# Packed columns copied tile by tile ahead of the centring products, and one image's turns moved into the next block

## The diff under test

Copies `x_un` into a new tile `x_tile`, in which the 128 columns of each tile lie side by side. POOL copies two thirds of the rows while the last row of windows is still worked on, ACT and DVE the two ends once packing is done. The centring products and the transposes read `x_tile`. The tail's products, square and sum go first.

The turns of image 0 leave `window_attention`. They stand in `token_attention` with those of image 1, as 12 chunks in one list (image, side, chunk, bank): three ahead of job 0, the others behind jobs 0, 1, 2, 4 and 5. DVE copies them all out but one. The f16 high part of image 1 is made by DVE in that block instead of by ACT in the first. Column sums start at job 6 instead of 4. `parts0` moves to memory that both blocks share.

```diff
@@ window_attention
+        def tile_columns(eng_copy, q0, q1, done):
+            src = x_un[:].rearrange("p i j -> p (i j)")[:, HT * q0:HT * q1].rearrange("p (q t) -> p t q", t=HT)
+            eng_copy(x_tile[:, :, q0:q1], src).then_inc(done, 1)
+
+        Q_FIRST = SHIFT * HW // HT
+        Q_TWO = (SHIFT + 2 * WIN) * HW // HT
+        Q_THREE = (SHIFT + 3 * WIN) * HW // HT
...
+            pool.wait_ge(packed, 2)
+            tile_columns(pool.tensor_copy, Q_FIRST, Q_TWO, tiled_first)
+            pool.wait_ge(packed, 4)
+            pool.wait_ge(tiled_first, 1)
+            tile_columns(pool.tensor_copy, Q_TWO, Q_THREE, tiled_first)
...
-            pe.wait_ge(packed, 13)
+            pe.wait_ge(packed, 10)
+            pe.wait_ge(packed_dve, 3)
...
-            for k, (t0, t1) in enumerate(TC):
-                for t in range(t0, t1):
-                    end = pe.matmul(t_banks[k][:, (t - t0) * 128:(t - t0 + 1) * 128], flat[:, t:HFULL:HT], centre[:], start=True, stop=True)
-                end.then_inc(un_mm, 1)
             for m, at in ((centre, 0), (ident, IMAGES * C)):
...
+            pe.wait_ge(tiled_first, 2)
+            pe.wait_ge(tiled, 2)
+            for k, (t0, t1) in enumerate(TC):
+                for t in range(t0, t1):
+                    end = pe.matmul(t_banks[k][:, (t - t0) * 128:(t - t0 + 1) * 128], x_tile[:, t, :], centre[:], start=True, stop=True)
+                end.then_inc(un_mm, 1)
             for k, (t0, t1) in enumerate(TC):
                 for t in range(t0, t1):
-                    end = pe.transpose(part_banks[1][k][:, (t - t0) * 128:(t - t0 + 1) * 128], flat[:, t:HFULL:HT], ident)
+                    end = pe.transpose(part_banks[1][k][:, (t - t0) * 128:(t - t0 + 1) * 128], x_tile[:, t, :], ident)
...
-            pe.wait_ge(hi_done, 2)
             pe.wait_ge(lo_done, 1)
-            for k, (t0, t1) in enumerate(PC):
-                for side in range(2):
...
-                    end.then_inc(part_mm, 1)
+            idle_products(pe, ps_o[:], ident16, 1)
...
+            act.wait_ge(packed, 10)
+            act.wait_ge(packed_dve, 3)
+            tile_columns(act.copy, 0, Q_FIRST, tiled)
...
-            act.copy(parts[1][:, :, 0, :], un[:, 1]).then_inc(hi_done, 1)
-            for k, side in ACT_PARTS:
-                act.wait_ge(part_mm, 2 * k + side + 1)
-                act.copy(*part_out(k, side)).then_inc(part_ev, 1)
...
+            dve.wait_ge(packed_dve, 3)
+            dve.wait_ge(packed, 10)
+            tile_columns(dve.tensor_copy, Q_THREE, 128, tiled)
...
-            for k, side in DVE_PARTS:
-                dve.wait_ge(part_mm, 2 * k + side + 1)
-                dve.tensor_copy(*part_out(k, side)).then_inc(part_ev, 1)
@@ token_attention
+        TURNED = [(0, 0, 0, 6), (0, 1, 0, 7), (0, 1, 1, 3), (0, 1, 2, 6), (0, 1, 3, 7), (0, 0, 1, 6), (0, 0, 2, 7), (0, 0, 3, 6),
+                  (1, 0, 0, 7), (1, 0, 1, 6), (1, 0, 2, 7), (1, 0, 3, 6)]
+        BY_ACT = 1
+        IMAGE_1 = 8
...
+            def turn_chunk(at):
+                i, side, k, bank = TURNED[at]
+                if at == IMAGE_1:
+                    pe.wait_ge(parts_in, 2)
+                same = [j for j in range(at) if TURNED[j][3] == bank]
+                if same:
+                    wait_out(pe, same[-1])
                 t0, t1 = PC[k]
                 for t in range(t0, t1):
                     m = rows_of(t)
...
+                    end = pe.transpose(psum[:, bank].bitcast(F16)[0:3 * C, (t - t0) * 128:(t - t0) * 128 + m],
+                                       parts[i][0:m, t, side:side + 3, :].rearrange("p a c -> p (a c)"), ident16[0:m, 0:m])
+                end.then_inc(turn_mm, 1)
+
+            turns_behind = {0: (3, 4), 1: (5,), 2: (6, 7), 4: (8, 9), 5: (10, 11)}
+            for at in range(3):
+                turn_chunk(at)
+            for at in range(3):
+                wait_out(pe, at)
             pe.wait_ge(const, 3)
...
                 run(j)
-                if 1 <= j <= 3:
-                    for k in ((0, 1), (2,), (3,))[j - 1]:
-                        turn_left(k)
-                if j == 4:
-                    pe.wait_ge(left1_ev, len(PC))
+                for at in turns_behind.get(j, ()):
+                    turn_chunk(at)
+                if j == 0:
+                    wait_out(pe, 4)
+
+                if j == 5:
+                    wait_out(pe, len(TURNED) - 1)
...
-                    if JOB["s", i, s] <= j - 2 and j >= (4, NS + 5)[i]:
+                    if JOB["s", i, s] <= j - 2 and j >= (6, NS + 5)[i]:
...
+            act.wait_ge(turn_mm, BY_ACT + 1)
+            act.copy(*turned_chunk(BY_ACT)).then_inc(turn_act, 1)
...
+            for at in range(IMAGE_1):
+                if at != BY_ACT:
+                    chunk_out(at)
+            dve.tensor_copy(parts1[:, :, 0, :], un[:, 1]).then_inc(hi1_in, 1)
+            dve.wait_ge(hi1_in, 1)
             dve.tensor_tensor(parts1[:, :, 1, :], un[:, 1], parts1[:, :, 0, :], ALU.subtract).then_inc(parts_in, 1)
             dve.tensor_copy(parts1[:, :, 2, :], parts1[:, :, 0, :]).then_inc(parts_in, 1)
...
-            for k, (t0, t1) in enumerate(PC):
-                dve.wait_ge(left1_mm, k + 1)
-                n0, n1 = 128 * t0, min(128 * t1, N)
-                dve.tensor_copy(left[1][0:3 * C, n0:n1], turn_bank(k)[:, 0:n1 - n0]).then_inc(left1_ev, 1)
+            for at in range(IMAGE_1, len(TURNED)):
+                chunk_out(at)
```

More of the change, by code:

```diff
@@ L155, in window_attention @@
         x_un = sb("a_x_un", [128, HROWS, HW])
+        x_tile = sb("a_x_tile", [128, HT, 128])
         stats = sb("a_stats", [128, XG, 6])
@@ L180, in window_attention @@
         sq = sb("a_sq", [128, HT * 4 * C + IMAGES * C])
-        parts = [sb("a_parts0", [128, TILES, 4, C], F16), res["parts1"]]
+        parts0 = res["parts0"]
         ssq, length, scale = (sb(f"a_tok{i}", [128, IMAGES * TILES]) for i in range(3))
@@ L212, in window_attention @@
         hi_done, hi_copy, lo_done = sem("a_hi"), sem("a_hi_copy"), sem("a_lo")
-        part_mm, part_ev = sem("a_part_mm"), sem("a_part_ev")
+        tiled, tiled_first, packed_dve = sem("a_tiled"), sem("a_tiled_first"), sem("a_packed_dve")
         block = ctx.enter_context(nc.Block())
@@ L439, in _ @@
                 idle_products(pe, ps_o[:], ident16, count)
-            for i in range(IMAGES):
-                pe.wait_ge(unit_done, i + 1)
-                idle_products(pe, ps_o[:], ident16, 4)
-            pe.wait_ge(hi_done, 2)
+            pe.wait_ge(unit_done, 1)
+            idle_products(pe, ps_o[:], ident16, 4)
+            pe.wait_ge(unit_done, 2)
+            idle_products(pe, ps_o[:], ident16, 4)
             pe.wait_ge(lo_done, 1)
-            for k, (t0, t1) in enumerate(PC):
-                for side in range(2):
[L449 to L457, removed]
-                    end.then_inc(part_mm, 1)
[L460 to L466, removed]
+            idle_products(pe, ps_o[:], ident16, 1)
         @block.scalar
@@ L572, in _ @@
             act.copy(x_un[IMAGES * C:, 0:SHIFT, 0:SHIFT], x_res[0:IMAGES * C, HROWS - SHIFT:HROWS, HW - SHIFT:HW]).then_inc(packed, 1)
+            act.wait_ge(packed, 10)
+            act.wait_ge(packed_dve, 3)
+            tile_columns(act.copy, 0, Q_FIRST, tiled)
             act.wait_ge(zeroed, 8)
+            act.wait_ge(un_mm, 1)
+            act.activation(sq[0:TAIL, HT * 4 * C:], tail_bank[0:TAIL, 0:IMAGES * C], ACT.Square).then_inc(ln_a, 1)
+            act.copy(t_tm[0:TAIL, :, TILES - 1, :], tail_bank[0:TAIL, IMAGES * C:2 * IMAGES * C].rearrange("p (b c) -> p b c", c=C)).then_inc(tt_act, 1)
             for k in range(len(TC)):
-                act.wait_ge(un_mm, k + 1)
+                act.wait_ge(un_mm, k + 2)
                 act.activation(sq[:, 4 * C * 4 * k:4 * C * 4 * (k + 1)], t_banks[k], ACT.Square).then_inc(ln_a, 1)
-            act.wait_ge(un_mm, len(TC) + 1)
-            act.activation(sq[0:TAIL, HT * 4 * C:], tail_bank[0:TAIL, 0:IMAGES * C], ACT.Square).then_inc(ln_a, 1)
             def columns_out(k):
@@ L587, in columns_out @@
                 end.then_inc(tt_act, 1)
-            act.copy(t_tm[0:TAIL, :, TILES - 1, :], tail_bank[0:TAIL, IMAGES * C:2 * IMAGES * C].rearrange("p (b c) -> p b c", c=C)).then_inc(tt_act, 1)
+            columns_out(0)
             act.wait_ge(ln_v, 4)
@@ L593, in _ @@
             act.preload_act_table_set(EXP_LN_SET)
-            columns_out(0)
+            columns_out(1)
             act.wait_ge(unit_done, 1)
             for k in (0, 2):
-                act.copy(parts[0][:, :, k, :], un[:, 0]).then_inc(hi_done, 1)
-            columns_out(1)
+                act.copy(parts0[:, :, k, :], un[:, 0]).then_inc(hi_done, 1)
             columns_out(2)
-            act.wait_ge(unit_done, 2)
-            act.copy(parts[1][:, :, 0, :], un[:, 1]).then_inc(hi_done, 1)
-            for k, side in ACT_PARTS:
-                act.wait_ge(part_mm, 2 * k + side + 1)
```

(60 more changed lines are left out.)

## What the kernel has to compute

```python
x = x + window_attention(group_norm(x))            # 7x7 windows, shifted by 3
t = x.reshape(16, 3136, 32)

v  = (t - t.mean(-1)) / sqrt(t.var(-1) + 1e-5)     # LayerNorm of every token
xn = v / maximum(norm(v), 1e-12)
sim = softmax(einsum('bnd,bmd->bnm', xn, xn) / 0.5, axis=-1)
sim = sim + softmax(sim, axis=-2)
y  = v - 0.1 * einsum('bnm,bmd->bnd', sim, v)
t  = t + layer_norm(y) * ln_weight + ln_bias
t  = t + experts(layer_norm(t))
```

## Baseline

| | before |
|---|---|
| median of 3 runs | 463.06 us (462.90 to 463.18) |
| profiled execution, its own time | 463.46 us |
| its span, slowest core (6) | 461.6 us |
| spans of the 8 cores | 457.3 to 461.6 us |
| PE busy | 408.0 us (88%) |
| DVE busy | 346.8 us (75%) |
| ACT busy | 329.3 us (71%) |
| POOL busy | 56.4 us (12%) |

### Its profile

The page is one execution under the profiler, slowest core; times in us unless marked ns, Lnnn a source line. Parts: engine busy times, 40 slices in busy tenths (PEclk is TensorE's granted clock), DMA queues, the critical chain, the costliest instruction groups (busy, mean ns, idle before and its releaser), DMA issues. The chain is left out here.

```text
span 461.6 us, 8607 instructions; the slowest of 8 cores (457.3 to 461.6 us)
## 1 busy us (share of the span) xinstructions
PE 408.0 (88%) x3484; PEld 180.1 (39%) x3484; DVE 346.8 (75%) x434; ACT 329.3 (71%) x561; POOL 56.4 (12%) x63
## 2 busy tenths in 40 slices
PE   0599999989898989899999999989999999787595
PEld 0377877857521222123333333222333333223453
DVE  2575778783846423555999999999999999998552
ACT  2329769684899989999998889868989895212401
POOL 0675552300370000000000000000000000000000
PEclk9999999999999999999999999999999999999768
DMA  6000000000020000000000000000000000000001
GB/s 183 0 0 4 2 1 1 1 1 0 4 54 0 1 0 4 0 2 2 3 1 3 1 1 1 1 1 1 1 1 1 2 1 1 0 0 2 2 0 72
DMA packets 2034, 4.17 MB, mean 9 GB/s; under 512 B 569, under 2 KB 1129, under 8 KB 1994
## 3 DMA queue, kind: packets, MB, share of 16 engines
q1 hardware_dynamic: 1450, 2.95, 2.1%
q10 hardware_dynamic: 544, 0.66, 0.5%
HBM read 2.13 MB, written 0.84 MB: 6 GB/s over the span
## 5 line engine op out<-in xcount | busy, mean ns | idle before, releaser
L1376 DVE SCALAR_TENSOR_TENSOR b_wid<-b_prob 128x3136 f16<-128x3136 f32 (+1 forms) x50 | 168.2, 3416 | 3.6 <-ACT b_prob L1293 3.6
L1293 ACT ACTIVATE b_prob<-b_psum 128x784 f32<-128x784 f32 (+1 forms) x200 | 152.6, 827 | 22.8 <-PE b_psum L1097 11.7
L1177 PE MATMUL b_psum<-b_prob,b_u_sc 128*32 128x384 f32 (+3 forms) x800 | 86.2, 506 | 1.8 <-ACT b_y_out L1324 1.1
L1097 PE MATMUL b_psum<-right,left 99*128 99x392 f16 (+1 forms) x400 | 85.2, 332 | 1.5 <-ACT b_prob L1293 1.3
L1283 ACT ACTIVATE b_wid<-b_psum 128x1088 f32<-128x1088 f32 (+12 forms) x72 | 73.1, 1027 | 5.9 <-PE b_psum L1106 3.3
L1097 PEld LDWEIGHTS b_psum<-right,left 99*128 99x128 f16 (+1 forms) x400 | 30.4, 98 | 80.9 <-ACT b_prob L1293 65.5
L1106 PE MATMUL b_psum<-right,left 96*128 96x512 f16 (+8 forms) x188 | 45.6, 347 | 11.4 <-ACT b_wid L1283 8.6
L1017 DVE TENSOR_TENSOR b_prob<-b_wid,b_prob 128x1344 f32<-128x1344 f32 (+12 forms) x16 | 17.6, 1118 | 25.7 <-ACT b_wid L1283 25.6
L1654 POOL MEMSET gate<- 96x64 f32 x1 | 0.1, 148 | 288.6 <-POOLq L917 288.6
L1017 DVE TENSOR_TENSOR b_e_sum<-b_wid,b_e_sum 128x1344 f32<-128x1344 f32 (+12 forms) x16 | 19.6, 1240 | 19.2 <-ACT b_wid L1283 19.0
L1144 PE MATMUL b_psum<-b_wid,b_ones 128*32 128x392 f32 (+16 forms) x256 | 33.2, 429 | 0.1
(11 more groups left out here) (314 smaller groups left out, 464.5 us busy)
## 6 DMA issues: line engine op xcount, KB each, us to landing
a_x_cm<-x SPq DMA_DIRECT2D x1, 784.0 KB, 7.0
right<-left SPq DMA_DIRECT2D x3, 196.0 KB, 3.2
w_sb<-w SPq DMA_DIRECT2D x2, 256.0 KB
out<-d_o_all SPq DMA_DIRECT2D x1, 512.0 KB, 2.7
pack<-c_pack ACTq DMA_DIRECT2D x1, 374.0 KB, 9.4
out<-d_o_all SPq DMA_DIRECT2D x1, 288.0 KB, 2.9
b_col_dram<-b_row_sb SPq DMA_DIRECT2D x14, 1.5 KB
pack<-c_pack ACTq DMA_DIRECT2D x1, 131.0 KB, 6.8
```

The source lines that it names most:

```text
L1097: end = pe.matmul(out[:, a, :], left[i][0:rows, t * 128:t * 128 + m], right[i][0:rows, n0 + a * h:n0 + (a + 1) * h], start=True, stop=True)
L1177: end = pe.matmul(y_banks[q * C:(q + 1) * C, k, 0:w], u_sc[0:m, i, t, :], group_columns(prob[n % P_BUFS][0:m], q, k), start=t == 0, stop=F ...
L1293: act.activation(prob[n % P_BUFS][0:m, c * GR:(c + 1) * GR].rearrange("p (a n) -> p a n", a=2), bank_of(JOB["p", n, c])[0:m, :, 0:CH], ACT ...
L1376: dve.scalar_tensor_tensor(wid[n % W_BUFS][0:m, 0:N], p, PSCALE * C1 / C2, p, ALU.add, ALU.mult, accum_out=w_sum[0:m, n:n + 1]).then_inc(w ...
```

## On the chip

Change in run time: +1.0%.

| | before | after |
|---|---|---|
| median of the runs compared | 463.12 us (462.90 to 463.78) | 467.94 us (467.65 to 468.49) |
| ratio | | 1.0103, 95% interval 1.0086 to 1.0121 |
| profiled execution, its own time | 463.46 us | 467.65 us |
| slowest core and its span | core 6, 461.6 us | core 4, 465.9 us |
| spans of the 8 cores | 457.3 to 461.6 us | 458.1 to 465.9 us |

The change makes the kernel 1.0% slower, 4.8 us by the medians. The first view to look at is the cores of the changed kernel: their spans differ by 7.8 us, and so do their clocks.

What follows compares the result with a forecast made beforehand. A chain of packing, centring, unit tokens and image 0's turns bounds the kernel until the sums open, then ACT (busy 16.55 of 17.00 us). Gain 3.4 less loss 2.0 gives 1.4 us net: 461.7 us, between 459.7 and 463.7.

Steps and rivals of the forecast that it cites:

- The centring products: PE's 24 records after packing: contiguous weights cut them from 6.63 us to 2.6 to 3.6, likely 2.8.
- The sum: Whole change: 3.4 us gained on the centring chain, 2.0 lost at the sums' opening, 1.4 us net.
- The waits at the opening: Start of the sums' block: it opens about 3.65 us earlier, but ACT's later start and waits give back 5.7 us.
- the gain of the centring: Chain before the sums: 6.6 - 2.8 - 0.55 (later PE start) + 0.2 (tail's reduction), about 3.4 us.
- the loss at the opening: Start of the sums' block: 5.7 us of delays against 3.65 us of earlier opening, about 2.0 us lost.
- five places at the opening: ACT's delays: job 0 2.1 us, job 1 0.95, job 5 about 0.8, job 6 0.85, jobs 7 to 9 about 1.
- The strongest case against: Centring loads stay near strided rate (gain 1 us), sums' waits grow another 1 us: 465 us; slower by over 0.2%: chance 0.15.

## Review

### Why the prediction was wrong

**The main cause.** The change moved three turns and their copies ahead of the first job of the sums and more behind the next ones, so that PE stands still there in gaps of 0.7 to 1.6 us. On six of eight cores the granted clock of TensorE fell to the lower of its two levels (1.2 of 2.4 GHz) for part of the stretch from 116 to 136 us (mean 0.83 or 0.91), where three of eight had fallen before the change. On three cores, two of them among the six, it had fallen already in the last row of windows, ahead of the turns (mean 0.84 or 0.92 from 95 to 116 us). Counted from the first copy of packed columns, these seven cores reached the first probability in 116.64 to 118.51 us, 1.45 to 3.3 us later than the one that kept full clock (115.19). The kernel went from 463.12 to 467.94 us. With products without a use in the gaps around the opening, and nothing else changed, all eight cores kept full clock and took 115.15 to 115.19 us, and the time was 465.38. In a second run with these products, and more of them at the kernel's end, the clock held at the opening on all eight again, and one core fell in the last row of windows, ahead of the products. The Trainium skill, "TensorE: Matmul & The Clock Gate", Part 1, says that PE's clock is set between two levels by how busy PE has been; the trace agrees in that 0.83 became 1.00 when the waits were filled, though one core kept 1.00 with the same waits. Which cores fall differs from run to run: core 1, the one that kept full clock, had a mean of 0.988 over that execution and of 0.959 over the next.

**The centring products were forecast rightly.** It was said that contiguous weights bring 24 records to 2.6 to 3.6 us and that 3.4 us are gained. The products take 2.98 us for 6.63 before, and from the end of packing to the second square root on ACT, behind the tokens' sums of squares, the changed kernel takes 15.41 - 10.29 = 5.12 us for 17.58 - 9.10 = 8.48: 3.36 gained. The Trainium skill, "SBUF — State Buffer", Specifications (TRN2), says that consecutive reads want to hit the same 16-byte line, each new line costing a penalty. The trace agrees: a column every 48 bytes cost 0.28 us a record here, columns side by side 0.12.

**One term was missing: POOL's copies on DVE's time.** The sum had no term for them. But DVE's product of two operands in SBUF took 1.84 us instead of 0.57 while POOL copied, another one 0.83 instead of 0.36, and both are on the chain of the last row of windows: 1.19 us. With POOL's copies left out, packing was back at 9.10 us for 10.29. The Trainium skill, "SBUF — State Buffer", Who interferes with whom, says that a DVE instruction with two SBUF inputs contends with a GpSimd instruction that reads SBUF, and the second to come blocks; the trace agrees, as each of the two products began while POOL's copy ran and ended 0.2 to 0.4 us behind it. The clock's fall in the last row of windows goes with these copies too, on 5 of 32 cores of kernels with them and none of 32 without, and it costs another 1.5 us there; that they cause it was not tested by itself.

**The waits at the opening were forecast rightly in size.** It was said that the block opens 3.65 us sooner and that 5.7 us are given back. On the core at full clock it opens 3.54 us sooner (5.71 - 2.17), and 5.50 are given back by job 9: 2.13 ahead of job 0, 0.82 ahead of job 1, 0.85 ahead of job 5, 0.60 at job 6 and 1.16 up to job 9, less 0.06 between. So moving the turns loses by itself: with the turns moved and the strided products kept, cores at full clock reached the first probability 2.2 us later than before, and the kernel took 468.33 us.

**The step that failed.** The forecast summed the gain of the centring and the loss at the opening (3.4 less 2.0 us, 1.4 gained) as if all engines kept their speed. At full clock, and with POOL's copies left out, this holds: 113.96 to 113.99 us to the first probability for 115.38 before, 1.4 less. With POOL's copies, the term that was missing, 0.2 is left of it. What turned that into a loss is the clock, which the forecast did not mention, although it named five places at the opening where ACT comes later or waits, and although in the kernel before three of eight cores had fallen at the same opening (0.84, 0.87 and 0.94 from 116 to 126 us) and took 116.8 us where the others took 115.4. On the slowest core the low clock cost 3.2 us there (118.41 us for 115.19 at full clock). The strongest case against that was named, products whose weights still load at nearly the strided rate, did not come about.

**The end of the kernel added the rest.** The time is that of the slowest of eight cores. Behind the first probability the clock falls on every core while PE waits for the gates. Where it stays low for about 7 us a core takes 248 us from there to its end, where it stays low for 14 or 17 us it takes 250 to 252: two of eight in the profile before (250.7), six after (250.4 to 251.7). On the slowest cores that is 0.9 us of the loss. With filling products at the opening and at the end of both kernels, the changed one took 465.45 us and the one before 465.20, so no other cost of the change of 1.5 us or more is left. Why more cores stay low for longer behind the changed opening was not settled.

**What half would have paid.** With the copies by tile alone, the turns left in the first block, the kernel took 461.29 us (ratio 0.9944, 0.9921 to 0.9967): 2.1 us gained at the first probability. The clock held at the opening of the sums on every core, which may be luck: that opening is the one at which three of eight cores fell before the change.

### What to carry to other kernels

When a change lets PE wait more, even in gaps of about a microsecond, read the granted clock of every core around it, before the change too: here a sum that at full clock missed only the 1.2 us of POOL's copies was overtaken by 3 us of low clock. A copy handed to an idle engine is free only if it shares nothing with the engine on the chain; POOL's copies cost DVE 1.19 us here. A change of two halves is best timed half by half: one gained 2.1 us, the other lost 5.

### What the runs showed of the hardware that was not expected

The clock fell on some cores and not on others that ran the same instructions. At the opening of the sums, where PE waits 0.7 to 1.6 us at a time, it fell on six of eight in the changed kernel, on four with the turns moved alone and on three without POOL's copies. In the kernel before, whose longest wait there is 1.44 us, it fell on three. With products in the waits it fell at the opening on none of 16 cores in two runs of the changed kernel. In the last row of windows it fell on core 0 behind waits of 0.59, 0.46 and 0.42 us. Once it had fallen, the same eight turns took 1.06 us instead of 0.61.
